# Long cross attentions: the short last tile's products with the values, issued one step later behind the first bank of scores

**Profiler page.** How to read it: one execution, slowest core, us unless ns; L and a number is a source line. 1 busy time by engine, 2 the same in 40 slices (tenths; PEclk the granted TensorE clock), 3 DMA queues, 4 the chain that set the end, 5 groups by cost and what they waited for, 6 DMA issues and landing times.

```text
span 2752.8 us, 47877 instructions
## 1 busy us (share of the span) xinstructions
PE 2480.7 (90%) x19374; PEld 1866.2 (68%) x19374; DVE 1490.6 (54%) x3039; ACT 1104.0 (40%) x1831; POOL 626.8 (23%) x754
## 2 busy tenths in 40 slices
PE   6999999978898888779989999979998999999678
PEld 3778888645455467458767777757996778777445
DVE  5665564263552646457766555546666555455342
ACT  3333333232322322333255656534443555555421
POOL 1121111000000000110156565500004555555000
PEclk9999999989899889889999999988999999999779
DMA  3000000011001011022110010011211100000232
GB/s 124 25 25 25 25 25 31 19 65 53 22 31 53 0 46 58 24 85 92 48 49 26 29 46 26 2 62 62 92 47 49 49 26 26 26 26 2 84 108 100
DMA packets 74641, 124.72 MB, mean 45 GB/s; under 512 B 5653, under 2 KB 56119, under 8 KB 74424
## 3 DMA queue, kind: packets, MB, share of 16 engines
q1 hardware_dynamic: 74424, 121.66, 13.1%
HBM read 121.12 MB, written 0.52 MB: 44 GB/s over the span
## 4 chain that ended last, share of the span: by engine, by line
PE 74%; DVE 14%; ACT 4%; issue 2%; DVEq 2%; POOL 2%; POOLq 1%; DMA 1%; SPq 0%; ACTq 0%
PE ps L365 8%; PE ps L1417 7%; PE ps L874 7%; PE ps L380 6%; PE ps L1394 5%; PE ps L892 4%; PE ps L859 4%; PE ps L822 3%; PE ps L860 3%; PE ps L843 3%; PE ps L243 2%; PE ps L251 2%; PE ps L1788 2%; PE ps L1405 1%; DVE w_all L1194 1%
## 5 line engine op out<-in xcount | busy, mean ns | idle before, releaser
L1186 DVE TENSOR_REDUCE scratch<-ps 128x1 f32<-128x512 f32 (+1 forms) x512 | 270.5, 570 | 168.9 <-PE ps L860 168.7
L874 PE MATMUL ps<-consts,w_all 128*128 128x128 f32 (+1 forms) x1664 | 278.8, 281 | 38.4 <-DVE w_all L1194 23.4
L1125 ACT ACTIVATE w_all<-ps 128x512 f32<-128x512 f32 x256 | 153.5, 600 | 339.1 <-PE ps L874 339.1
L1130 ACT ACTIVATE w_all<-ps,scratch 128x512 f32<-128x512 f32 (+1 forms) x384 | 257.5, 708 | 6.5 <-DVE scratch L1188 6.5
L874 PEld LDWEIGHTS ps<-consts,w_all 128*128 128x128 f32 (+1 forms) x1664 | 195.5, 140 | 87.1 <-issue 33.3
L365 PE MATMUL ps<-rounded 128*128 128x512 f32 x984 | 240.2, 403 | 7.7 <-issue 5.3
L1194 DVE COPY w_all<-ps 128x512 f32<-128x512 f32 (+1 forms) x256 | 125.2, 489 | 215.7 <-PE ps L874 215.4
L1011 POOL TENSOR_TENSOR rounded<-w_all,rounded 64x512 fp32r<-64x512 f32 x240 | 231.9, 966 | 25.3 <-issue 1.3
L365 PEld LDWEIGHTS ps<-rounded 128*128 128x128 f32 x984 | 189.0, 195 | 51.1 <-DVE rounded L519 5.8
L1417 PE MATMUL ps<-scratch 128*128 128x256 f32 (+2 forms) x896 | 205.4, 383 | 0.0
L859 PE MATMUL ps<-rounded,hT_rounded 128*128 128x512 f32 (+1 forms) x512 | 202.0, 394 | 2.9 <-ACT scratch L1104 2.8
(11 more groups left out here) (369 smaller groups left out, 4158.0 us busy)
## 6 DMA issues: line engine op xcount, KB each, us to landing
scratch<-in_ctxT SPq DMA_DIRECT2D x32, 801.0 KB, 5.7
w<-in_w_l SPq DMA_DIRECT2D x16, 1024.0 KB, 7.6
scratch<-in_ctx SPq DMA_DIRECT2D x24, 512.0 KB, 5.6
w<-in_w_l SPq DMA_DIRECT2D x16, 512.0 KB, 4.2
w<-in_w_l SPq DMA_DIRECT2D x27, 256.0 KB, 3.2
scratch<-in_w_l SPq DMA_DIRECT2D x6, 1024.0 KB, 13.2
w<-in_fc_w SPq DMA_DIRECT2D x8, 512.0 KB, 4.7
w<-in_mproj_w SPq DMA_DIRECT2D x4, 1024.0 KB, 7.7
```

What stands on the lines that cost most here:

```text
L874: ins = pe.transpose(ps[0:n, 4, i * P:(i + 1) * P], self.p[J % 2][:, kt * P:kt * P + n], ident)
L1130: act.activation(self.p[J % 2][:, a:z], ps[:, 0:4, :].rearrange("p a b -> p (a b)")[:, a:z], ACT.Exp, bias=self.st[:, J % 2:J % 2 + 1]).th ...
L1186: dve.tensor_reduce(part[:, c:c + 1], bank(c, self.WIDTHS[c]), AX.X, ALU.max)
```

**Old kernel.**

| what | value |
|---|---|
| median of 3 runs | 2755.53 us (2754.73 to 2757.3) |
| the profiled execution's own time, its span | 2754.59 us, 2752.8 us |
| TensorE matmul busy, weight loads busy | 2480.7 us (90%), 1866.2 us (68%) |
| VectorE, ScalarE, GpSimd busy | 1490.6 us, 1104.0 us, 626.8 us |
| steady stretch of layer 2's cross attention, 1600 to 1700 us | PE 96.44, PEld 76.95, DVE 58.68, ACT 61.07 us busy; granted clock 1.00 |
| steady stretch of layer 3's, 2360 to 2460 us | PE 97.07, PEld 80.07, DVE 51.06, ACT 57.00 us busy; granted clock 1.00 |

**Computes.**

```python
# layer 3; layer 2 is the same with Wq for all three and without the biases
Q = _split_heads(query @ Wq.T + bq)          # 8 x 16 x 64 x 16
K = _split_heads(key @ Wk.T + bk)            # 8 x 16 x 1601 x 16
V = _split_heads(value @ Wv.T + bv)
scores = jnp.einsum('bhqd,bhkd->bhqk', Q, K) / jnp.sqrt(jnp.float32(HEAD_DIM))
attn = jax.nn.softmax(scores, axis=-1)
out = jnp.einsum('bhqk,bhkd->bhqd', attn, V)
return out.transpose(0, 2, 1, 3).reshape(B, S, H * Dh) @ Wo.T + bo
```

**Change tried.** Where the last tile's products are issued.

In each step the products of tile 12 (65 keys) are no longer issued behind those of tiles 8 to 11. They are issued one step later, behind the first bank of scores and ahead of the first turn. Behind the last step they come after the first turn's group. ScalarE's copy of bank 6 moves with them, from the end of its step `j == 0` to the head of step `j == 1`.

```diff
                         self.pe_scores(pe, b, j, (0,))
+                        if b or j >= 2:
+
+                            self.pe_pv(pe, b if j >= 2 else b - 1, (j - 2) % self.nj, [KT - 1])
                         if later:
                             self.pe_turn(pe, J - 1, (0,))
                         self.pe_scores(pe, b, j, (1, 2, 3))
@@
                         if later:
                             self.pe_pv(pe, *done, range(0, 8))
                             self.pe_turn(pe, J - 1, (3,))
-                            self.pe_pv(pe, *done, range(8, KT))
+                            self.pe_pv(pe, *done, range(8, KT - 1))
                 last = self.J(B, 0)
-                self.pe_turn(pe, last - 1, range(4))
+                self.pe_turn(pe, last - 1, (0,))
+                self.pe_pv(pe, B - 1, self.nj - 2, [KT - 1])
+                self.pe_turn(pe, last - 1, (1, 2, 3))
                 self.pe_pv(pe, B - 1, self.nj - 1, range(KT))
@@
                     for j in range(self.nj):
                         k, v = self.slots(b, j)
                         J = self.J(b, j)
+                        if j == 1 and b:
+                            self.act_rows(act, b - 1)
                         if b or j:
                             self.act_turn(act, J - 1)
                         self.act_exp(act, J, 0)
@@
                             if vb < B:
                                 self.act_v(act, vb, i, 5)
-                        if j == 0 and b:
-                            self.act_rows(act, b - 1)
```

**Outcome.** Change in run time: +0.23%.

| | before | after |
|---|---|---|
| median | 2754.40 us (2749.86 to 2758.08, 20 runs) | 2760.66 us (2755.79 to 2765.07, 20 runs) |
| span of the profiled execution | 2752.8 us | 2758.3 us |
| TensorE matmuls, weight loads busy | 2480.7 us, 1866.2 us | 2490.4 us, 1857.0 us |
| layer 2's attention, first to last load of scores | 414.7 us (1391.0 to 1805.7) | 417.7 us (1391.4 to 1809.1) |
| layer 3's attention, the same | 460.5 us (2106.1 to 2566.6) | 464.1 us (2109.5 to 2573.6) |

The ratio is 1.0023 with a 95% interval of 1.0016 to 1.0030: slower by 6.3 us (4 to 8 us). The last two lines give 3.0 and 3.6 us, 6.6 us together, so in these two executions the whole of it arose in the two stages that were changed. The granted clock was 1.00 in the steady stretches of both kernels (1600 to 1700 us and 2360 to 2460 us).

A forecast was written before the change was run, and what follows sets the result against it. TensorE was taken to set the time in the two long cross attentions; 2755.5 + 7 (0.06 us in 126 steps) + 2 for ScalarE's copy gave about 2764 us. Predicted: 2763 us, 8 in 10 between 2742 and 2775.

The forecast's parts named there:

- The saving: In each step of both long cross attentions, scores load about 0.10 us after tile 11's loads: 0.32 us a step saved.
- The added price: Between first bank of scores and first turn, tile 12's loads add 0.38 us a step: 0.27 plus 0.24, less turn's gain.
- 0.06 us more a step: Net of saving and added time in both long cross attentions: each step 0.06 us longer, 7 us over 126 steps.
- ScalarE's copy of the sums: Copy of summed products now ahead of ScalarE's first copy of turned tiles, once per batch row: 2 us, guessed for 16 times.
- The way to the other side: Tile 12's loads slip beneath the long score matmul, saving 23 us: 2733 us; chance of faster by over 0.2%: 0.27.

**Why the prediction was right.**

The main cause of the outcome: the tile's products were moved from a place beside other products, where they waited 0.18 us for VectorE, to a place between full-width matmuls, where each visit to the 32-column shape of the array costs more than the move saves. The move saved 0.33 us a step and cost 0.39 us, in 126 steps. The runs show that it is the visit: with the same products one step later but joined to the next block of products of the same shape, the kernel took 2729.6 us, 24 us less than before; with the same products cut into two visits it took 2815.1 us, 54 us more than the changed kernel's 2760.7 us, without any work added. It is not the tile's own semaphore waits either: joined to the block it keeps them, and its loads run on without a gap.

- The saving. The prediction took it as 0.32 us a step: the wait and the tile's loads go, and the scores' load comes 0.10 us behind tile 11's loads instead of behind tile 12's. Measured: 0.33 us (0.42 us before, 0.09 us after). With the tile's products left out altogether the kernel took 2714.0 us, 38 us less, or 0.30 us in each of 126 steps. Right, and well over the 0.18 us that the table of waits shows as wait.
- The added price. The prediction took it as 0.38 us a step, from the fact that loads of 32-column tiles behind full-width matmuls had not begun until 0.17 us after the loads before them: 0.27 us until the tile's loads begin, 0.24 us for them, and 0.13 us that the loads of the first turn (four exponential tiles turned behind them) give back. Measured: 0.39 to 0.40 us. Its parts were a little off and in part made up for each other: against the first scores' load the turn's loads began 0.56 us later than before (0.90 us behind it, where it was 0.34 us), not 0.51 us later, since the tile's loads began 0.32 us behind the old start of the turn and not 0.27 us; the turn's four loads then gave back 0.16 us, not 0.13 us.
- Hence 0.06 us more a step, and 7 us in 126 steps (0.06 x 126 is 7.6). Measured: 6.3 us more in the whole. The mechanism is the one that was forecast, but 0.06 us is the small difference of two terms of over 0.3 us; an error of 0.05 us in one of them, as the start of the tile's loads had, is 6 us, so that it came out this close is in part luck.
- ScalarE's copy of the sums. The prediction added 2 us because it "now stands ahead of its first copy of turned tiles". This term was wrong. The end of step `j == 0` and the head of step `j == 1` are the same place in ScalarE's order, so the diff's lines on ScalarE change nothing there: the copy stood ahead of that copy of turned tiles before, too. Only what the copy waits for comes later: its waits for the products grew from 7.8 to 11.9 us in the first stage (8 times) and from 8.1 to 12.1 us in the second (7 times). In the step that was looked at none of it reached TensorE: the step with the sorting of rows grew from 2.66 to 3.06 us up to that sorting's loads (1609.02 to 1611.68 before, 1610.24 to 1613.30 after), 0.40 us like the added price of any other step, and its loads idle 0.17 us in both. Without the 2 us the sum would have been 2762.5 us; another 1.1 us of it is the kernel before, which took 2754.4 us over 20 runs and not 2755.5 us.
- The way to the other side, that the tile's loads slip beneath the long score matmul. They did not: 0.37 us of idle time stands ahead of them, and they begin 0.32 us after that matmul does (1604.16 to 1604.48). Nor is it the length of that matmul: with the tile behind the first turn, whose matmuls are short, and the turn early again, the kernel took 2767.9 us.

The Trainium skill, "TensorEngine Tiling (Array Packing)", section Tiling Modes, states that changing the tiling mode, and not just the tile, drains the TensorE. The traces agree with it: in the steps shown the loads of 32-column tiles behind full-width matmuls idle 0.17 to 0.37 us, where the turn's full-width loads behind the same score matmul began while it streamed.

That it is the array that empties, and not some other hold on the loads at a change of shape, no run here tells apart. Nor did any run put four small full-width products in the tile's place; that the shape makes the price is read from the same products costing 0.10 us beside their own shape. Shown is that each visit has its price, behind the long score matmuls and behind the short ones of the turn.

**What to carry to other kernels.**

Before you move matmuls to fill or dodge a wait, look at the shape of their neighbours. Here a visit of four small loads between full-width matmuls cost 0.39 to 0.43 us, and next to products of their own shape the four loads cost 0.10 us. Postpone such work to the next block of its own shape, not to the nearest free place. To price a gap, read the starts of weight loads from one fixed point of a step to the next: the idle time that the table of waits shows was 0.18 us where 0.33 us was to be had, and 0.17 us where the visit cost 0.43 us.

**What the runs showed of the hardware.**

- A visit's price was the same with two loads as with four: the time from its first load to the next full-width load was 0.23 us with two and 0.24 us with four, and the step grew by 0.39 us for one visit of four loads and by 0.81 us (1.71 to 2.52 us) for two visits of two. Visits of more loads were not tried.
- The price did not depend much on the matmul ahead either: 0.39 us behind a matmul of 512 columns, 0.43 us behind those of 128. A long matmul ahead makes the idle time longer (0.37 us against 0.17 us), but then the turn behind the visit loads freely (four loads in 0.42 us instead of 0.59 us).
